# Turned results first, operand pieces ahead of w1, two batches side by side, and fixed addresses for the experts' first rows

## The diff under test

- In the first attention, TensorE turns results (`turn_y`) before it does the next `attend`; ScalarE takes the first part of the maxima ahead of the exponential, and VectorE takes their remainder one unit earlier, behind both maxima of unit u.
- The last unit of the operands of batches 4 to 7 is projected and split at the end of the first attention; operand pieces are loaded two groups at a time, at once for all, and w1 is spread over other steps.
- In the pair stage, the two batches' `attend` products go to partitions 0 and 32 of one bank, and the output projections read rows 0 and 32. `u_c` is copied by two activations instead of one. `rank_c` stands ahead of `down_c`.
- Tiles 0 to 63 are now the first 128 rows of expert 0 to 63, at fixed addresses and with fixed weights; only the other 95 tiles come from the table. The table has 96 entries (24 words) instead of 164 (41 words). There are 159 tiles as before.

```diff
-CAUSAL_UNITS = {-3: (1, 2), -1: (2, 0), 0: (2, 1), 1: (2, 2), 3: (3, 0), 4: (3, 1), 5: (3, 2)}
-VALUE_TURNS = {-3: 0, -2: 1, 2: 2, 6: 3}
+COND_TURN, COND_LAST, LAST_UNIT = 14, 15, (1, 2)
+W1_LOADS = {-1: 1, 0: 1, 1: 1, 2: 1, 4: 1, 5: 1, 6: 2, 8: 1, 9: 1, 10: 1, 11: 1, 12: 1, 13: 1, 14: 1, 15: 1}
+CAUSAL_UNITS = {-1: (2, 0), 0: (2, 1), 1: (2, 2), 3: (3, 0), 4: (3, 1), 5: (3, 2)}
+VALUE_TURNS = {-3: 1, 2: 2, 6: 3}
...
-TILES = (B * C * TOP + E * 127) // 128
-LIST = TILES + 5
+CAPACITY = B * C
+STATIC = E
+MORE = (B * C * TOP - 1) // 128
+TILES = STATIC + MORE
 PACK = 4
+LIST = (MORE + PACK) // PACK * PACK
...
 # sync, load_a(n, j): two groups in one piece
+                heads, groups, row = slice(2 * HG * j, 2 * HG * (j + 1)), slice(2 * j, 2 * j + 2), 0
                 for size in RUNS:
+                    sp.dma_start(q_a[n % 2][row:row + size * DA, heads, :],
...
 # sync, causal stage
             load_xa(0)
+            store_a(*LAST_UNIT)
+            for j in range(2):
+                sp.wait_ge(a_max, 2 * j + 1)
+                load_a(1, j)
             def step(b):
+                for n in range(2, B // QUAD):
+                    if b == QUAD * n - 5:
+                        for j in range(2):
+                            sp.wait_ge(a_exp, G * b + 2 * j + 2)
+                            load_a(n, j)
...
+                if b in W1_LOADS:
...
+                    for k in range(W1_LOADS[b]):
+                        chunk = sum(W1_LOADS[a] for a in W1_LOADS if a < b) + k
+                        load_weights(w1_all, w1, chunk * (E // B), E // B)
...
 # sync, tiles
+            sp.wait_ge(tabled, 1)
+            def load_rows(t):
+                if t < STATIC:
+                    rows = xs_d[t * CAPACITY:t * CAPACITY + 128, :]
+                else:
+                    row = sp.snap(first_rows[t % 2], min_val=0, max_val=E * CAPACITY - 128)
+                    rows = xs_d[bass.ds(row, 128), :]
+                sp.dma_start(x_rows[:, t % AHEAD, :], rows).then_inc(d_rows[t % AHEAD], 16)
+            for t in range(AHEAD):
+                load_rows(t)
             sp.wait_ge(tabled, 3)
...
 # tensor, first attention
-                    if now:
-                        if u in (3, 5, 7):
-                            attend(b, (u - 3) // 2)
-                        if u in (5, 7):
-                            turn_y(b, (u - 5) // 2)
+                    if behind and u in (1, 3):
+                        turn_y(b - 1, 2 + u // 2)
+                    if now and u in (5, 7):
+                        turn_y(b, (u - 5) // 2)
+                    if now and u in (3, 5, 7):
+                        attend(b, (u - 3) // 2)
...
+                    if u == 4 and b == COND_TURN:
+                        turn_v(0, PV)
+                    if u == 4 and b == COND_LAST:
+                        project_a(*LAST_UNIT, PV)
...
 # tensor, pairs
-                        mm = pe.matmul(ps[0:DC + 1, N_C, b * T:(b + 1) * T], v_c[:, n % 2, b, c, :], probs_c[:, b, c, :],
+                        mm = pe.matmul(ps[32 * b:32 * b + DC + 1, N_C, 0:T], v_c[:, n % 2, b, c, :], probs_c[:, b, c, :],
...
-                        mm = pe.matmul(ps[:, N_C + c, b * OUT_C:b * OUT_C + C + 1], u_c[:, at:at + 128], wo_ext[:, 0:C + 1],
+                        part = slice(32 * b, 32 * b + DC + 1)
+                        mm = pe.matmul(ps[:, N_C + b, c * OUT_C:c * OUT_C + C + 1], u_c[part, c * 128:(c + 1) * 128], wo_ext[part, 0:C + 1],
...
                 if behind:
+                    rank_c(n - 1)
                     down_c(n - 1, 0)
                     turn_rows_c(n - 1, 1)
-                    rank_c(n - 1)
...
 # tensor, tiles
+            def weights_of(w_all, t):
+                if t < STATIC:
+                    return w_all[:, t, :]
+                expert = pe.snap(found[t % 4], min_val=0, max_val=E - 1)
+                return w_all[:, bass.ds(expert, 1), :].rearrange("p e t -> p (e t)")
...
 # scalar, first attention
+                    if ahead and u in (0, 4):
+                        first_part(b + 1, u // 4)
                     if now:
                         weigh(b, u)
-                    if ahead and u in (0, 4):
-                        first_part(b + 1, u // 4)
...
 # vector, first attention
                         largest(next_b, 2 * next_u)
-                    if ahead and u in (1, 5):
+                        largest(next_b, 2 * next_u + 1)
+                    if ahead and u in (0, 4):
                         rest_part(b + 1, u // 4)
-                    if there(next_b):
-                        largest(next_b, 2 * next_u + 1)
```

## The computation

```python
# x: (16, 128, 256), cond: (16, 256)
# 1. attention over T with 16 heads of 8 channels, keys masked by cond
Q, K, V = proj(Wq), proj(Wk), proj(Wv)             # C=128 channels
att = softmax(mask(Q @ K.T / sqrt(8)) )
y = (att @ V)                                      # back to (16, 128, 256)
# 2. causal attention over the 128 channels as positions: 16 heads, 4 key groups, 16 per head
x = x + causal_attention(y)
# 3. one-head attention (width 8) with its output tiled over the heads and projected by Wo
h = cond2(x, mask)
# 4. feed-forward: shared part (512 wide) and 64 experts, 6 of them for each of 2048 tokens
shared = relu2(h @ up) @ down
route_w = top 6 of 64 experts by sigmoid scores, from 4 of 8 groups
routed = sum_e route_w[:, e] * (relu2(h @ w1[e]) @ w2[e])
out = x + shared + routed
```

## The kernel as it stood

| | |
|---|---|
| median of 3 runs | 907.91 us (905.54 to 914.86) |
| profiled execution | 906.59 us, span 904.8 us |
| mean granted TensorE clock | 0.901 |
| TensorE busy | 702.5 us (78%) |
| VectorE busy | 559.8 us (62%) |
| ScalarE busy | 476.5 us (53%) |
| GpSimd busy | 424.1 us (47%) |
| causal stage | 304 to 441 us |
| pair stage | 441 to 595 us |
| last sends | 595 to 628 us |
| table of tiles ready | 621.05 us |
| first rows landed | 630.92 us |
| TensorE's first tile product | 636.72 us |
| last tile | about 850 us |

### Its profile

The page is one execution under the profiler, slowest core; times in us unless marked ns, Lnnn a source line. Parts: engine busy times, 40 slices in busy tenths (PEclk is TensorE's granted clock), DMA queues, the critical chain, the costliest instruction groups (busy, mean ns, idle before and its releaser), DMA issues.

```text
span 904.8 us, 18292 instructions
## 1 busy us (share of the span) xinstructions
PE 702.5 (78%) x5255; PEld 455.8 (50%) x5255; DVE 559.8 (62%) x1571; ACT 476.5 (53%) x996; POOL 424.1 (47%) x523
## 2 busy tenths in 40 slices
PE   2788888888778879769599999960899999999400
PEld 1233333333334435434257777750788898889300
DVE  2678788887774546535237788772455565556276
ACT  2167777776666335336125433530577777777300
POOL 4434533343243245424002756675367777777400
PEclk8579999999999989889679999995799999999855
DMA  3654456444324366685323546543467776667597
GB/s 111 144 149 122 117 166 149 116 136 125 87 63 131 111 172 174 166 190 155 102 71 114 192 158 208 205 173 114 121 200 212 210 214 212 198 199 206 201 362 273
DMA packets 111848, 147.77 MB, mean 163 GB/s; under 512 B 19617, under 2 KB 97002, under 8 KB 110730
## 3 DMA queue, kind: packets, MB, share of 16 engines
q1 hardware_dynamic: 92250, 109.94, 43.1%
q0 software_dynamic: 16848, 34.44, 10.6%
q10 hardware_dynamic: 2656, 2.25, 0.7%
HBM read 95.60 MB, written 59.01 MB: 171 GB/s over the span
## 4 chain that ended last, share of the span: by engine, by line
PE 57%; DMA 16%; DVE 11%; issue 6%; SPq 3%; POOL 3%; ACT 3%; ACTq 0%; POOLq 0%; DVEq 0%
DMA step_region<-xs_d 7%; PE ps L772 7%; DVE weights_region L1432 6%; PE ps L1136 5%; PE ps L1118 5%; PE ps L707 4%; DMA step_region<-base_d 3%; PE ps L1025 3%; PE ps L1125 3%; PE ps L1053 3%; PE ps L788 3%; POOL xs_d L1888 2%; DMA step_region<-ka_parts 2%; PE ps L966 2%; PE ps L672 2%
## 5 line engine op out<-in xcount | busy, mean ns | idle before, releaser
L1901 POOL DMA_INDIRECT y_tok<-step_region x159 | 153.3, 964 | 72.0 <-issue 30.6
L1432 DVE TENSOR_REDUCE weights_region<-ps 128x2 f32<-128x512 f32 x256 | 164.1, 683 | 32.6 <-PE ps L707 32.0
L1205 ACT ACTIVATE weights_region<-ps 128x1024 f32<-128x1024 f32 x128 | 130.0, 1024 | 30.4 <-PE ps L751 29.3
L1888 POOL DMA_INDIRECT xs_d<-step_region x96 | 93.4, 973 | 95.4 <-issue 79.1
L1737 DVE COPY step_region<-ps 128x256 f32<-128x256 f32 x159 | 67.5, 425 | 100.0 <-PE ps L1125 92.3
L707 PE MATMUL ps<-weights_region 51*128 51x256 bf16 x512 | 92.8, 289 | 35.8 <-DVE weights_region L1432 20.1
L1118 PEld LDWEIGHTS ps<-weights_region,step_region 128*128 128x128 f32 x636 | 94.3, 193 | 12.5 <-issue 3.2
L1118 PE MATMUL ps<-weights_region,step_region 128*128 x636 | 99.0, 279 | 0.3 <-DVE step_region L1737 0.3
L1136 PE MATMUL ps<-weights_region,step_region 128*128 x318 | 97.1, 388 | 0.0
L1368 ACT ACTIVATE step_region<-ps,step_region 128x256 f32<-128x256 f32 x159 | 75.4, 474 | 27.3 <-PE ps L1136 26.9
L751 PE MATMUL ps<-weights_region 54*128 54x256 bf16 x512 | 86.0, 277 | 0.0
(11 more groups left out here) (226 smaller groups left out, 1381.5 us busy)
## 6 DMA issues: line engine op xcount, KB each, us to landing
step_region<-xs_d SPq DMA_DIRECT2D x159, 132.0 KB
step_region<-y_tok SPq DMA_DIRECT2D x16, 768.0 KB, 5.1
xs_d<-in_zeros SPq DMA_DIRECT2D x16, 528.0 KB, 4.0
weights_region<-in_w SPq DMA_DIRECT2D x16, 512.0 KB, 4.6
weights_region<-in_w SPq DMA_DIRECT2D x8, 1024.0 KB, 7.5
step_region<-x_d SPq DMA_DIRECT2D x16, 256.0 KB, 3.1
q_parts<-weights_region SPq DMA_DIRECT2D x24, 128.0 KB, 2.5
k_parts<-weights_region SPq DMA_DIRECT2D x24, 128.0 KB, 2.4
```

Source lines behind the costliest of these rows:

```text
L1205: act.activation(probs[:, u % 4, :, :, :].rearrange("p h c t -> p h (c t)"), ps[:, 2 + 2 * (u % 2):4 + 2 * (u % 2), :], ACT.Exp).then_inc( ...
L1432: dve.tensor_reduce(neg_max[:, b % 2, :, h], ps[:, h % 2, :].rearrange("p (c t) -> p c t", c=KC), AX.X, ALU.max, negate=True).then_inc(max ...
L1888: pool.indirect_dma_start(xs_d, bass.IndirectOffsetOnAxis(ap=send_to[:, k, b, j:j + 1], axis=0), x6[:, k, b, j, :], None).then_inc(c_sent[ ...
L1901: pool.indirect_dma_start(y_tok, bass.IndirectOffsetOnAxis(ap=store_to[:, k:k + 1], axis=0), y_sb[:, k, :], None).then_inc(d_out[k], 16)
```

## A guess before measuring

Five stages run one behind another; each saving is read from its own stage and the savings add: 5 + 15 + 9 + 6 = 35 us, so 873 us from 907.9, range 858 to 890.

## On the chip

The edit saved 4.9% of the run time.

| | before | after |
|---|---|---|
| median | 906.7 us (4 runs, 903.8 to 914.9) | 863.7 us (4 runs, 862.2 to 868.3) |
| ratio | | 0.9511 (95% interval 0.9461 to 0.956) |
| profiled execution | 906.59 us | 868.28 us |
| mean granted clock of it | 0.901 | 0.889 |

What follows compares the result with a forecast made beforehand.

Steps and rivals of the forecast that it cites:

- first attention: Attention over heads, to 304 us: TensorE's wait for the maxima's remainder and VectorE's for turned results both shrink, saving 5 us.
- causal stage: Causal attention, to 441 us: 12 of 22.7 us of TensorE idle time ended by operand loads, plus 3 us of clock.
- pairs: Feed-forward by pairs, to 595 us: attend and output products two at a time save 11.6 us, 9 us after some taken back.
- table: Row sends and table, to 637 us: 24 words and fixed addresses remove about 6 us of TensorE's wait after first rows.
- only a partner: Attention over heads: VectorE, idle 34.9 us before the reciprocals, only accompanies TensorE, so 5 us was taken.
- rival with ScalarE: Attention over heads: ScalarE waits for turned maxima, costing 48 us against 30 saved, 926 us; slower in all given 0.02.
- 12 us less waiting for operand pieces: Causal attention: last unit projected a stage earlier and loads ahead of w1 take 12 us of 22.7 us idle.
- 3 us of clock: Causal attention: granted clock below 1 in both stretches; 3 us to be gained from it.
- Ranking ahead: Pair stage: the ranking ahead of its inputs, with busy VectorE, takes back some of 11.6 us, leaving 9 us.
- The tiles: Expert tiles, last stage: they stay 159, with hardly any gain.

## Afterwards

### Why the prediction was right, and where its steps missed

The forecast was 873 us, range 858 to 890, and 863.7 us was measured. The direction and the range held. Of the four gains that were added up (first attention 5, causal stage 15, pairs 9, table 6 us), only the last came at its size in the two profiled executions: 20.5, 9.4, 0.2 and 6.7 us. That the sum, 35 us, lies near the 38.3 us of the two executions is in part luck: a first term four times too small made up for two that were too large.

**The main cause: one small operation of VectorE stood in front of everything.** Turned results and the turned row maxima share one PSUM bank, number 7. TensorE may write the next turned results only when VectorE has subtracted the first part of the maxima from what lies there (`rest_part`, 0.40 us). Before the change VectorE did that one unit late, between two maxima that themselves waited for TensorE's next scores. TensorE's wait for it from 60 to 280 us, before (us in total, times, longest):

```profile
PE ps L788 <- DVE weights_region L1439: 13.6, 14, 1.0
```

Here is one such place in the trace before, then the same place after (start, length, engine, line; idle before and what ended it in brackets):

```profile
207.13 0.40 DVE L1439 TENSOR_TENSOR weights_region<-ps,weights_region 8x256 f32<-8x256 f32 x1
...
207.69 0.41 PE L788 MATMUL ps<-id,weights_region 128*128 128x128 f32 x2 [0.97 <-DVE weights_region L1439]
...
209.31 1.29 DVE L1432 TENSOR_REDUCE weights_region<-ps 128x2 f32<-128x512 f32 x2 [0.71 <-PE ps L707]
```

```profile
190.81 0.40 DVE L1474 TENSOR_TENSOR weights_region<-ps,weights_region 8x256 f32<-8x256 f32 x1
...
191.58 0.44 PE L814 MATMUL ps<-id,weights_region 128*128 128x128 f32 x2
...
193.24 1.29 DVE L1467 TENSOR_REDUCE weights_region<-ps 128x2 f32<-128x512 f32 x2
```

Before, TensorE stands 0.97 us, and everything behind it in its order is late with it: the projection, the next scores, and so VectorE's next maximum, which idles 0.71 us. After, the remainder is done 0.4 us before TensorE comes to the transposes, and neither waits. With only VectorE's old place for the remainder put back in the changed kernel it took 888.8 us, 19 us more by the ratios (0.9719 against 0.9511), TensorE again stood 21.6 us in 220 for it, and the first attention ended at 312.1 us instead of 283.6. With ScalarE's old place for the first part (behind the exponential) put back as well it took 886.4 us. The first attention's new orders alone, in the kernel before, gave a ratio of 0.9692: 28 us of the 44 us that the ratio of the whole change stands for. So the causal stage, the pairs and the table together brought some 16 us (7 to 26 us by the intervals), where 30 were forecast.

**First attention: 5 us forecast, 20.5 us measured.** The two waits, 13.6 us of TensorE for the remainder and 34.9 us of VectorE for the turned results, were read from the right rows. The failed step is their weight: they were cut to 5 us because VectorE was "only a partner". TensorE's wait counts in full, as everything behind it starts late: it was 0.97 us a batch, and a batch became 1.03 us shorter where it went, as the next table shows.

**How the parts combine.** This is the time of one batch of the first attention (own arithmetic, the mean of nine batches, from the turned maxima of the third to those of the twelfth; the granted clock was 1.00 there in every trace):

| us a batch | attend first | turned results first |
|---|---|---|
| first part and remainder late | 15.67 (before) | 15.71 |
| remainder alone late | not run | 15.72 |
| first part alone late | not run | 14.69 |
| both early | 14.64 | 14.10 (after) |

The new orders in the kernel before, without the rest of the change, gave 14.10 us too. Turning first saves 0.54 us a batch when the maxima are early, and nothing when they are late: two transposes of a batch instead of one then stand for the remainder (27 waits in 220 us instead of 14), and that takes the gain back. The place of the remainder alone is worth 1.62 us a batch once results are turned first, about what TensorE stands for it there (21.6 us in 26 waits, two a batch). The order of results pays only once the bank they share is free in time.

The starts of the causal stage say the same less cleanly: 304.1 us before, 291.7 us with the attend products first and the maxima early, 283.6 us after, but 309.5 us with both maxima orders late and 312.1 us with the remainder alone late. The new kernels carry the unit and the turn moved in from the causal stage, 1.9 us (283.6 against 281.7 us without them). And the two late ones had a lower granted clock at the end, 0.89 and 0.78 from 250 to 281 us, against 1.00 before. Ahead of that the kernel with both late was level with the kernel before: the last maxima of the fourteenth batch were turned at 247.7 us in the one and at 248.2 us in the other.

**The rival with ScalarE didn't come.** The forecast named, as the way to slower, ScalarE waiting in order for turned maxima, 48 us. It does wait: 8.7 us in 220 before the first part, 28 times. But its waiting before the exponentials fell at the same time, from 27.1 to 11.6 us. With ScalarE's old order alone put back the kernel took 870.3 us, 6 us more by the ratio, which the intervals don't settle, but 8.1 us more in the stage and 0.59 us more a batch: taking the first part early helps.

**Causal stage: 15 us forecast, 9.4 us measured.** The forecast was 12 us less waiting for operand pieces, as a unit is projected a stage earlier and loads stand ahead of w1, and 3 us from a higher clock. There are fewer such waits, but there is a new one. TensorE's waits of the opening part, before (304 to 402 us) and after (284 to 370 us):

```profile
PE ps L843 <- DMA step_region<-ka_parts: 19.4, 6, 5.6
```

```profile
PE ps L871 <- DMA step_region<-ka_parts: 9.1, 3, 6.7
PE ps L892 <- DMA weights_region<-step_region: 4.3, 2, 4.1
```

The operand waits fell by 10.3 us. But the operand pieces now start together, next to GpSimd's copies of the maxima into the query operands, which are only 4 KB each; these landed after 2.1 us in the median before and after 7.0 us now, and TensorE stands 4.1 us for one of them. The copies in the first 22 us of the stage, before, then after (KB each, median us to landing):

```profile
weights_region<-step_region POOLq DMA_DIRECT2D x9, 4.0 KB, 2.1
```

```profile
weights_region<-step_region POOLq DMA_DIRECT2D x9, 4.0 KB, 7.0
```

The forecast had no term for what else was in the DMA queues. The Trainium skill says, in "DMA: Bandwidth & Descriptors", section "Issuing engines are not separate DMA queues", that transfers from the scalar, sync or gpsimd engine run on the same 16 DMA engines and interleave; the 7.0 us of GpSimd's small transfers beside SyncE's large ones agree with that. The 3 us of clock did not come at all: the mean granted clock of the stage was 0.91 before and 0.90 after. TensorE's busy time there fell from 107.1 to 105.1 us, about the 1.9 us of work that moved into the first attention, and its idle time by 7.4 us. No run undid the causal part alone, so its size is read from traces: the stage took 138.3 us before and 135.5 us with the attention's orders alone (in its longest execution), and 125.3 to 131.1 us in the six kernels that carry the change to it.

**Pairs: 9 us forecast, 0.2 us in the profiled execution.** The forecast took TensorE's work as the whole of the stage: 11.6 us less for products side by side, of which 2.6 would be taken back. The arithmetic of the products held: 1.82 to 0.97 and 1.08 to 0.64 us, 1.29 us instead of the 1.45 assumed, and the period of a pair at full clock fell from 17.82 to 16.78 us, 8.3 us for eight pairs. What was missing is the clock. The granted clock of the first pairs was lower in the profiled execution after. First and second pair before, then after:

```profile
452.41:473.95 21.54, 19.75 (x72) 12.50 (x73) 7.81 (x26) 3.73 (x7) 0.00 (x0) 0.70 0.22 75
473.95:491.77 17.82, 17.82 (x96) 13.36 (x95) 13.22 (x46) 8.07 (x11) 2.02 (x2) 1.00 0.17 53
```

```profile
422.85:447.24 24.39, 22.42 (x73) 14.79 (x73) 8.11 (x27) 3.89 (x8) 0.00 (x0) 0.53 0.19 66
447.24:467.29 20.05, 20.02 (x96) 15.09 (x95) 15.28 (x55) 8.10 (x12) 4.67 (x5) 0.83 0.30 94
```

A mean of 0.53 is nearly all at the lower level, 1.2 GHz. All eight kernels enter the stage after TensorE idled 6.52 us, so this idle doesn't separate them. Nor is it the new products: with them put back one by one the first pair again had a clock of 0.54 and took 26.2 us. The first pair took 2.9 us longer and the second 2.2 us longer, though their products are cheaper. From the first to the eighth pair's turned maxima (own arithmetic from the starts in the traces) the five kernels with products side by side needed 124.3 to 133.3 us, the changed one the most, though they have the same pair stage. The three with products one by one needed 131.8 us (the kernel before), 138.1 us (only the attention's orders changed, in its longest execution) and 139.2 us (only the products put back). The gain is real at a given clock, and about as large as the scatter that comes with the clock. Why the clock fell earlier or later is left open: nothing was run on it. With only the products put back the kernel took 871.0 us, 5 us more by the ratio, which the intervals (0.9487 to 0.9643, 0.9461 to 0.956) don't settle.

On the products themselves, the Trainium skill's page "TensorEngine Tiling (Array Packing)", section "Theoretical Speedup", gives a factor of up to 2 where one dimension is 64 or less and up to 4 at 32 or less. Here two products lie side by side, so at most 2 is to be had; the attend products went from 1.82 to 0.97 us, a factor of 1.9, and the output products from 1.08 to 0.64 us, a factor of 1.7, so the trace agrees.

**Ranking ahead.** Taking the ranking (`rank_c`) ahead of `down_c` was booked as a cost and was a gain: from the last pair's turned maxima to the start of the first send that GpSimd waits for, it took 11.6 us before (584.25 to 595.89) and 9.7 us after (556.11 to 565.83). It took 9.7 us too with the products one by one and the ranking still ahead, so the 1.9 us don't come from the products.

**Table: 6 us forecast, 6.8 us measured** from the landing of the sends to the first tile product (9.0 to 2.3 us). The forecast was that fewer words to load and fixed addresses take away the 5.80 us for which TensorE stood after the first rows had landed. Before, its idle time of 18.43 us ended with "issue", time in which it waits for nothing that the profile shows; in the kernel's order its loads of the table's words stand there. Now it ends with the rows themselves:

```profile
636.72 1.08 PE L1125 MATMUL ps<-id,step_region 128*128 128x128 f32 x4 [18.43 <-issue]
```

```profile
599.93 1.19 PE L1149 MATMUL ps<-id,step_region 128*128 128x128 f32 x4 [12.40 <-DMA step_region<-xs_d]
```

All six kernels with the new table show the second form (12.0 to 12.4 us), and the one with the attention's orders alone, and so the old table, shows the first (18.36 us, "issue"). Fixed addresses and 24 instead of 41 words came together, and weren't tried apart. The tiles gave 1.5 us with no cause looked for.

### What to carry to other kernels

When a wait of the engine with the longest chain is ended by a small operation of another engine, and all later work stands behind it in order, count that wait in full, and look for the place in the other engine's order where the small operation could already be done. Move work ahead only together with what frees its buffer: turning results first saved nothing while the remainder was late, and 8 us with the remainder early. Where transfers are brought together to be early, ask which small transfer on somebody's path now lands among them, and where the stage's clock varies between runs by more than the gain, judge the gain by stretches at the same granted clock.

### What the hardware showed beyond that

GpSimd's copies of 4 KB landed after 2.1 us in the median at the start of the causal stage before, and after 7.0 us when two-group operand pieces of up to 384 KB and two of w1 of 512 KB were issued in the same 22 us, where there had been pieces of up to 192 KB and one of w1.

A pair of the same work took 17.90 us at a granted clock of 1.00 and 19.59 us at a mean of 0.91, and such stretches came and went inside a stage where TensorE was busy all the time.
